# RWKV time mix: the up-projections of four token mixes issued on four 32-row strips in two rounds, later places for the tail

### Which function is being tuned?

```python
xa = _ln(x, ln1_w, ln1_b)
sx = jnp.concatenate([state[:, 1:2] - xa[:, :1], xa[:, :-1] - xa[:, 1:]], axis=1)
xxx = jnp.tanh((xa + sx * maa_x) @ maa_w1).reshape(b, l, 5, DM)
xxx = jnp.einsum('blfd,fde->blfe', xxx, maa_w2)          # the five up-projections
xm = xa[:, :, None] + sx[:, :, None] * (maa_stack + xxx) # the five mixes
xk, xw, xv, xr, xg = (xm[:, :, j] for j in range(5))
w = jnp.exp(-jnp.exp(time_decay + jnp.tanh(xw @ td_w1) @ td_w2))
r, k, v = xr @ Wr.T, xk @ Wk.T, xv @ Wv.T
g = jax.nn.silu(xg @ Wg.T)
# scan over the tokens, per head:
#   a = k_t[..., :, None] * v_t[..., None, :]
#   out = einsum('bhi,bhij->bhj', r_t, u * a + s);  s = a + w_t[..., :, None] * s
# tail: out is centred and scaled per head (mean, variance), * gn_w + gn_b, * g
```

### What was edited?

Four of the five up-projections (all that use `w2a`) are issued together: at half slot 2 for the first 256 features and at half slot 7 for the others, each time as four matmuls in a row that lie on different strips of 32 rows and write different banks. The fifth has its own place at half slot 10. The mixes are evicted at half slots 3, 5, 8, 9 and 11 (before 3, 4, 7, 16 and 20), into five buffers instead of three. The matmuls and evictions of v move from half slots 8 to 10 to 12 to 14; td2, r, the tail's variance and what follows it move by one to three half slots. The SyncE list isn't touched. Lines are shown without their first 16 blanks; context is left out.

```diff
--- before
+++ after
@@ -756,7 +756,7 @@
-mf = [tile(ctx, f"C_mix{i}", [P, KC, T]) for i in range(3)]
+mf = [tile(ctx, f"C_mix{i}", [P, KC, T]) for i in range(NMIX)]
...
@@ -778,7 +778,7 @@
-ORDER = (2, 1, 0, 3, 4)
+ORDER, MB = (2, 1, 0, 3, 4), FB + FA
...
@@ -877,16 +877,24 @@
-    def up(b, i, to, *freed):
-        f = ORDER[i]
-        w2, r = (w2a if f < 4 else w2b), slice(DM * (f % 4), DM * (f % 4) + DM)
+    def up_strips(b, c2, *freed):
+        for i in range(4):
+            PE.wait_ge(*freed[i])
+        for c in range(2):
+            m = 2 * c2 + c
+            for i in range(4):
+                r = slice(DM * ORDER[i], DM * ORDER[i] + DM)
+                ins = PE.matmul(MB[i][:, c * T:(c + 1) * T], w2a[r, 0, m * P:(m + 1) * P], tx_t[r, 0, :], start=True, stop=True)
+                if c == 1:
+                    ins.then_inc(*w2mm.inc())
+    def up_last(b, *freed):
...
-                ins = PE.matmul(to[c2][:, c * T:(c + 1) * T], w2[r, 0, m * P:(m + 1) * P],
-                                tx_t[r, f // 4, :], start=True, stop=True)
+                ins = PE.matmul(FA[c2][:, c * T:(c + 1) * T], w2b[0:DM, 0, m * P:(m + 1) * P], tx_t[0:DM, 1, :], start=True, stop=True)
...
@@ -904,7 +912,7 @@
-            PE.wait_ge(*(centred(2 * (c - 2) + 1) if c >= 2 else mixed(10 * c + 1)))
+            PE.wait_ge(*(mixed(10 * c + 5) if c < B else centred(2 * (c - 2) + 1)))
...
@@ -912,7 +920,7 @@
-            PE.wait_ge(*(centred(2 * (c - 2) + 2) if c >= 2 else mixed(10 * c + 2)))
+            PE.wait_ge(*(mixed(10 * c + 6) if c < B else centred(2 * (c - 2) + 2)))
...
@@ -929,51 +937,47 @@
         elif s == 2:
...
-            up(b, 0, FB, xa_made(2 * b + 1), xa_made(2 * b + 2))
-        elif s == 3:
-            up(b, 1, FA, tx(b + 1), tx(b + 1))
-        elif s == 6:
-            up(b, 2, FA, mixed(10 * b + 3), mixed(10 * b + 4))
-        elif s in (8, 9):
-            c2 = s - 8
-            PE.wait_ge(*added(NMIX * b + 1))
-            PE.wait_ge(*mixed(10 * b + 5 + c2))
+            up_strips(b, 0, xa_made(2 * b + 1), xa_made(2 * b + 2), tx(b + 1), tx(b + 1))
+        elif s == 7:
+            up_strips(b, 1, *[centred(2 * o + i + 1) if o >= 0 and i < 2 else mixed(10 * b + i + 1) for i in range(4)])
+        elif s == 10:
+            up_last(b, mixed(10 * b + 7), mixed(10 * b + 8))
+        elif s in (12, 13):
+            c2 = s - 12
+            PE.wait_ge(*added(NMIX * b + 2))
+            PE.wait_ge(*mixed(10 * b + 9 + c2))
...
         elif s == 11:
-            PE.wait_ge(*added(NMIX * b + 2))
-            PE.wait_ge(*(cv(2 * b) if b else mixed(10 * b + 1)))
+            PE.wait_ge(*added(NMIX * b + 1))
+            PE.wait_ge(*(cv(2 * b) if b else mixed(10 * b + 5)))
...
-        elif s == 13:
+        elif s == 14:
...
-                    PE.wait_ge(*(pv(2 * b) if b else mixed(10 * b + 2)))
+                    PE.wait_ge(*(pv(2 * b) if b else mixed(10 * b + 6)))
...
-        elif s == 15:
-            up(b, 3, FA, *[veps(2 * o + c2 + 1) if o >= 0 else v_made(2 * b + c2 + 1) for c2 in range(2)])
         elif s == 16:
...
-        elif s == 19:
-            up(b, 4, FA, mixed(10 * b + 7), mixed(10 * b + 8))
-        elif s in (21, 22):
-            c2 = s - 21
+        elif s in (22, 23):
+            c2 = s - 22
...
-            plain_T(FB[c2], wr, mf[0], c2).then_inc(*mmp.inc())
+            plain_T(FB[c2], wr, mf[3], c2).then_inc(*mmp.inc())
         elif s in (24, 25):
...
-            PE.wait_ge(*mixed(10 * b + 9 + c2))
-            plain_T(FA[c2], wg, mf[1], c2).then_inc(*mmp.inc())
+            PE.wait_ge(*(veps(2 * o + c2 + 1) if o >= 0 else v_made(2 * b + c2 + 1)))
+            plain_T(FA[c2], wg, mf[4], c2).then_inc(*mmp.inc())
         elif s == 30:
...
@@ -1003,7 +1007,7 @@
-        elif s == 12:
+        elif s == 15:
...
@@ -1016,7 +1020,7 @@
-        elif s == 18:
+        elif s == 19:
...
@@ -1041,10 +1045,10 @@
-            if 1 <= c <= B and s == 7:
-                coefficients(c - 1, 1)
...
+            if 1 <= c <= B and s == 8:
+                coefficients(c - 1, 1)
...
@@ -1081,8 +1085,8 @@
-        elif s in (9, 10):
-            c2 = s - 9
+        elif s in (13, 14):
+            c2 = s - 13
...
@@ -1094,7 +1098,7 @@
-        elif s == 14:
+        elif s == 15:
...
@@ -1130,20 +1134,20 @@
     def tail(b, s):
-        if s == 6:
+        if s == 7:
...
-        elif s == 15:
+        elif s == 16:
...
-        elif s == 16:
+        elif s == 18:
...
-        elif s == 20:
+        elif s == 21:
...
@@ -1165,19 +1169,18 @@
 def dve_program():
-    def mix(b, i):
-        f, bank = ORDER[i], FB if i == 0 else FA
-        if i >= 3:
-            DVE.wait_ge(*(mmp(8 * b + 2) if i == 3 else tdmm(b + 1)))
-        elif b:
-            DVE.wait_ge(*mmp(8 * b - 3 if i == 0 else 8 * b - 1 if i == 1 else 8 * b))
-        for c2 in range(2):
-            DVE.wait_ge(*w2mm(10 * b + 2 * i + c2 + 1))
-            for c in range(2):
-                m = 2 * c2 + c
-                ins = DVE.scalar_tensor_tensor(mf[i % 3][:, m, :], bank[c2][:, c * T:(c + 1) * T],
-                                               stack[:, KC * f + m:KC * f + m + 1], sx[:, m, :], ALU.add, ALU.mult)
-            ins.then_inc(*mixed.inc())
+    def mix(b, c2, i):
+        f = ORDER[i]
+        if b and c2 == 0:
+            DVE.wait_ge(*mmp(8 * b if i == 2 else 8 * b - 1))
+        DVE.wait_ge(*w2mm(10 * b + (4 * c2 + i + 1 if i < 4 else 9 + c2)))
+        bank = MB[i] if i < 4 else FA[c2]
+        for c in range(2):
+            m = 2 * c2 + c
+            ins = DVE.scalar_tensor_tensor(mf[i][:, m, :], bank[:, c * T:(c + 1) * T],
+                                           stack[:, KC * f + m:KC * f + m + 1], sx[:, m, :], ALU.add, ALU.mult)
+        ins.then_inc(*mixed.inc())
...
@@ -1219,8 +1222,9 @@
     def front(b, s):
         if s in MIX_AT:
-            mix(b, MIX_AT[s])
-        elif s == 23:
+            for c2, i in MIX_AT[s]:
+                mix(b, c2, i)
+        elif s == 24:
...
         elif s in (25, 26):
...
@@ -1274,23 +1278,23 @@
-        elif s == 13:
+        elif s == 16:
...
-        elif s == 16:
+        elif s == 18:
...
-        elif s == 19:
+        elif s == 20:
...
-    MIX_AT = {3: 0, 4: 1, 7: 2, 16: 3, 20: 4}
+    MIX_AT = {3: ((0, 0), (0, 1)), 5: ((0, 2), (0, 3)), 8: ((1, 0), (1, 1)), 9: ((1, 2), (1, 3)), 11: ((0, 4), (1, 4))}
...
@@ -1306,7 +1310,7 @@
-            if 1 <= c <= B and s == 8:
+            if 1 <= c <= B and s == 10:
...
@@ -1315,8 +1319,8 @@
 def pool_program():
...
-        POOL.wait_ge(*mixed(10 * b + 2 * i + 2))
-        POOL.tensor_tensor(mf[i % 3][:, :, :], mf[i % 3][:, :, :], xaT[:, :, 1:T + 1], ALU.add).then_inc(*added.inc())
+        POOL.wait_ge(*mixed(10 * b + (5 + i if i < 4 else 10)))
+        POOL.tensor_tensor(mf[i][:, :, :], mf[i][:, :, :], xaT[:, :, 1:T + 1], ALU.add).then_inc(*added.inc())
...
@@ -1346,7 +1350,7 @@
-    ADD_AT = {2: 0, 3: 1, 4: 2, 9: 3, 11: 4}
+    ADD_AT = {4: 1, 5: 0, 7: 2, 9: 3, 10: 4}
...
```

### Where does the old version spend its time?

The page is one execution under the profiler, slowest core; times in us unless marked ns, Lnnn a source line. Parts: engine busy times, 40 slices in busy tenths (PEclk is TensorE's granted clock), DMA queues, the critical chain, the costliest instruction groups (busy, mean ns, idle before and its releaser), DMA issues. The chain is left out here.

```text
span 4464.4 us, 68950 instructions
## 1 busy us (share of the span) xinstructions
PE 3963.3 (89%) x24992; PEld 3218.6 (72%) x24992; DVE 2571.6 (58%) x5804; ACT 1775.8 (40%) x4451; POOL 2505.8 (56%) x2090
## 2 busy tenths in 40 slices
PE   6899997899789998999987699878888887999999
PEld 5777775798566666666654588667777766899998
DVE  5666665343477778787786466556666663121211
ACT  4666664333122222222222333256666653333332
POOL 3666665111388888888888466547676771111110
PEclk8999999999788888898897799979999998999999
DMA  4444443322245445454444322244444423000000
GB/s 129 120 120 120 121 120 87 132 88 74 72 114 134 117 127 134 117 129 121 134 127 118 95 67 71 66 118 113 114 120 117 117 73 106 20 29 20 29 20 20
DMA packets 312931, 431.54 MB, mean 97 GB/s; under 512 B 69809, under 2 KB 217777, under 8 KB 312593
## 3 DMA queue, kind: packets, MB, share of 16 engines
q1 hardware_dynamic: 305680, 401.96, 34.3%
q0 software_dynamic: 6912, 25.17, 1.4%
HBM read 267.64 MB, written 58.72 MB: 73 GB/s over the span
## 5 line engine op out<-in xcount | busy, mean ns | idle before, releaser
L1326 POOL TENSOR_TENSOR C_V<-C_S,C_rT 128x1024 f32<-128x1024 f32 x256 | 551.7, 2155 | 134.0 <-DVE C_S L1262 133.9
L688 POOL TENSOR_SCALAR A_s<-A_s,A_rsum 128x256 f32<-128x256 f32 x512 | 467.4, 927 | 232.9 <-DVE A_rsum L661 231.2
L688 POOL TENSOR_SCALAR E_s<-E_s,E_rsum 128x256 f32<-128x256 f32 x512 | 471.2, 934 | 225.4 <-DVE E_rsum L661 225.1
L2000 DVE TENSOR_TENSOR F_hp_lo<-F_h,F_hp_hi 128x512 fp32r<-128x512 f32 x128 | 90.0, 704 | 464.5 <-ACT F_hp_hi L1965 464.5
L484 ACT ACTIVATE E_s<-E_s,E_smin 128x256 f32<-128x256 f32 x512 | 257.4, 504 | 207.9 <-DVE E_smin L575 198.6
L484 ACT ACTIVATE A_s<-A_s,A_smin 128x256 f32<-128x256 f32 x512 | 257.4, 504 | 206.5 <-DVE A_smin L575 196.1
L1262 DVE TENSOR_TENSOR_SCAN C_S<-bank,C_K 128x512 f32<-128x512 f32 x256 | 311.5, 1217 | 47.2 <-POOL C_K L1336 34.6
L1251 DVE TENSOR_TENSOR C_V<-C_V,vbank 128x1024 f32<-128x1024 f32 x256 | 308.6, 1206 | 13.2 <-DMA C_V<-act_vT 13.2
L1336 POOL TENSOR_TENSOR C_K<-C_V 128x508 f32<-128x508 f32 x256 | 275.5, 1076 | 50.0 <-DVE C_V L1251 49.9
L988 PE MATMUL bank<-C_V,C_gather 128*32 128x256 f32 x2048 | 186.3, 429 | 73.5 <-DVE C_yT L1270 49.0
L575 DVE CUSTOM_DVE_ANT_0 E_s<-vbank,E_mb 128x256 f32<-128x256 f32 x512 | 194.6, 417 | 65.8 <-PE vbank L374 65.7
(11 more groups left out here) (390 smaller groups left out, 12487.3 us busy)
## 6 DMA issues: line engine op xcount, KB each, us to landing
C_V<-act_vT SPq DMA_DIRECT2D x256, 512.0 KB
A_Qs<-A_QKp_hi SPq DMA_DIRECT2D x128, 128.0 KB, 2.5
A_Ks<-A_QKp_hi SPq DMA_DIRECT2D x128, 128.0 KB, 2.5
E_Ks<-E_QKp_hi SPq DMA_DIRECT2D x128, 128.0 KB, 2.5
E_Qs<-E_QKp_hi SPq DMA_DIRECT2D x128, 128.0 KB, 2.6
A_raw<-in_ctx SPq DMA_DIRECT2D x16, 512.0 KB, 4.0
A_whole<-in_xT SPq DMA_DIRECT2D x16, 512.0 KB, 5.2
A_Qs<-A_QKp_lo SPq DMA_DIRECT2D x64, 128.0 KB, 2.7
```

The lines of the kernel that those rows point to most:

```text
L688: POOL.tensor_scalar(sm[h % NS][:, t, :], sm[h % NS][:, t, :], rsum_t[:, t, h:h + 1], None, ALU.mult).then_inc(*normed.inc())
L1326: POOL.tensor_tensor(Vk[N % NV][:, :, :].rearrange("p j (t e) -> p j t e", e=2), Sx[N % NX][:, :, :, None].broadcast_to([P, JQ, TP, 2]), r ...
L2000: DVE.tensor_tensor(hp[n % NH][1][:, :, :], hf[n % 2][:, :, :], hp[n % NH][0][:, :, :].bitcast(F32), ALU.subtract).then_inc(*lo_h.inc())
```

### How fast was the old version?

| | value |
|---|---|
| median of 3 runs | 4469.55 us (4458.15 to 4477.59) |
| the profiled execution's own time | 4466.09 us |
| its span in the trace | 4464.4 us |
| mean granted TensorE clock | 0.929 |
| busy over the span | PE 3963.3 us (89%), DVE 2571.6 us (58%), POOL 2505.8 us (56%), ACT 1775.8 us (40%) |
| first to last mix on VectorE | 1154.4 to 2373.2 us |
| busy from 1200 to 2300 us, of 1100 us | PE 1003.22, PEld 699.87, DVE 870.90, ACT 273.24, POOL 939.48; granted clock 0.87 |

### Did it help?

New time over old: 1.0299, so slower.

The changed kernel takes 4599.64 us (median of 4 runs, 4585.67 to 4603.69), against 4466.33 us for the kernel before (median of 4 runs beside it): 133.3 us more, ratio 1.0299 with a 95% interval of 1.028 to 1.0318. It is slower by 3%, and outside the range that was given.

The account below looks back on a forecast made before the run. The prediction took the VectorE and GpSimd unit chain as the bound: plus 5.9 us at unit 10, minus about 4 us of later waits, gives plus 2 us a turn, plus 30 us over 15 turns: 4500 us, range 4415 to 4560.

Parts of the forecast that it names:

- plus 5.9 for the stall at unit 10: Time mix, VectorE at unit 10: load of V issues at 1727.7, lands at 1731.7, 5.9 us after its use before.
- about 4 that shorter waits later on would give back: Time mix, after unit 10: lighter half slots shorten later waits for VectorE, minus about 4 us a turn.
- TensorE would save 6 us a turn: TensorE in the time mix: side by side, strip matmuls fall from 78.7 to some 20 us in ten turns.
- little of it would lie on the path: Time mix: little of TensorE's 6 us a turn lies on the VectorE and GpSimd unit chain.
- V, and with it its stores, would come 9 us later: SyncE queue: v four half slots later, near 10 us, less time its add gains, taken as 9 us.
- the load would land 4.0 us after its issue: Load of V for unit 10: lands in the 4.0 us that a 512 KB load took elsewhere.
- The wait for the square root: VectorE's reciprocal: its 4.02 us wait, behind which GpSimd idled 3.58 us, should mostly go with a half slot more room.
- the load would be the stall that sets the end and not the decay or the variance: Follow-up forecast, variance evicted one half slot later: load for unit 10 still sets the end, time within 25 us of 4600 us.
- the strongest way to a gain: Time mix: stores or loads cost no wait, TensorE's saving counts in full, 4390 us; chance of over 0.5% faster 0.29.

### Why the direction was right and the size wrong

The main cause of the loss is a DMA queue. SyncE issues the 16 stores of V and the loads of V for the scan on one list. A turn scans 16 units, each of which takes two half slots of some 2.5 us. The change moves V's matmuls four half slots later, the stores wait for them, and the load for unit 10 waits behind the stores. VectorE then idles 7.2 to 9.4 us a turn at unit 10 (8.0 in the turn read), and 168.6 us in all for such loads, against 13.2 us before (17 us of the 168.6 fall in the last turn, which has no stores). With nothing changed but the stores' place on that list, behind three more loads, the changed kernel took 4433.1 us in place of 4599.6, and the wait was 8.4 us. With nothing changed in the kernel before but its stores held some 8 us longer, it took 4574.4 us, 103.6 us more.

The forecast added 2 us a turn: plus 5.9 for the stall at unit 10, minus about 4 that shorter waits later on would give back. Measured were 133.3 us over 15 turns, 8.9 us a turn. Both terms failed, the stall by more: moving the stores away gave back 11.1 us a turn where 5.9 were put, and the new lists without that stall gained 1.8 us a turn (27.5 us, with the stores at the same place in both kernels) where 4 were put.

Point by point:

- That TensorE would save 6 us a turn and that little of it would lie on the path: right on both. TensorE was busy 86 us less, 5.4 us a turn. With all four up-projections on one strip TensorE was busy 103.5 us longer, 6.5 us in each of 16 turns, and the kernel took only 5.5 us more, which is within its uncertainty. On the strips, the Trainium skill (TensorEngine Tiling (Array Packing), Key Properties) says that different tiles can load weights and multiply in parallel; the trace agrees: 16 matmul records took 1.14 us on four strips and 3.69 us on one at the same granted clock of 1.00, a factor of 3.2.
- That V, and with it its stores, would come 9 us later: right in what it did to the wait. The stores came 10.8 us later, counted from VectorE's product for unit 4, and VectorE came to unit 10 1.6 us later, so it reached unit 10 15.7 us after the first store before and 6.6 us after it now, 9.1 us less.
- That the load would land 4.0 us after its issue: wrong, and with it the term of the stall, the larger of the two that failed. The figure came from another 512 KB load in another layer. Here it landed 6.93 us after its issue, and 6.86 us in the kernel before with held stores; in one turn of the kernel before, unchanged, VectorE waited for it and it had taken 6.68 us. It isn't the stores ahead that make it long: with the stores moved behind three more loads, loads of V landed 6.6 to 7.0 us after issue with no store for 65 us ahead of them. The term was put at 5.9 us; with the measured landing, the measured 9.1 us of shift and the 7.6 us of store issue it is 8.0 us, which is the wait in the trace. The term also left out two waits on the same queue: 1.38 us in that turn for the load of the unit behind, which landed 4.14 us after the first, and the column that `shift` needs, 39.2 us in all where it cost 5.3, and 8.5 with the stores moved. The Trainium skill (DMA: Bandwidth & Descriptors, Queues, rings and completion order) says that on each DMA engine descriptors are consumed in ring order; the trace agrees in that the loads for units 10, 11 and 12, issued at 1776.8, 1777.5 and 1778.1, landed one after another at 1783.7, 1787.9 and 1792.0.
- That about 4 us a turn would be given back by shorter waits later on: wrong, the second step that failed. With the stores at the same late place in both kernels, so that neither had the stall, the new lists took 27.5 us less than the old ones, 1.8 us a turn. The wait for the square root did vanish (50.3 us before, none after), as forecast; the wait for the variance grew in its place from 36.7 to 111.3 us.
- That the load would be the stall that sets the end and not the decay or the variance: right. With the variance evicted one half slot later the changed kernel took 4591.1 us, and 4433.1 us with the stores behind three more loads as well; both times the wait moved to the decay with the time unchanged.
- That the strongest way to a gain was a queue that costs nothing, at 4390 us, because TensorE's saving would then count in full: wrong in its reason. The queue can be made to cost nothing, but only by moving the stores, and TensorE's saving didn't count even then. With the stores out of the way the change gains 0.8% against before (4433.1 us), of which 8 us is the store's place by itself. Hardly any of the other 27.5 us comes from TensorE's time, since giving the strips up cost 5.5 us. What in the new order gives it (lighter half slots behind unit 10, no wait for the square root) wasn't isolated; GpSimd's wait for the scan was 109.2 us over the span there, against 128.8 us in the kernel before with its stores at the same place, and the granted clock from 1400 to 2200 us was 0.91 against 0.88.

### What carries over to other kernels?

When a producer is moved later in a kernel whose engines run fixed lists, look at everything that stands behind its consumers on every list, the list of the DMA queue first: a store that waits for a late result holds up each load that follows it, needed sooner or not. Measure the lead of each such load (use minus issue) in the trace before; here it was 7.1 us of which landing takes 6.9, so there was nothing to give. Take the landing from a turn in which an engine did wait for that very load. Time saved on an engine that isn't waited for is worth what the engine that is waited for gets out of it, here 5.5 us for 103.5 us.

### What did the runs show of the hardware that wasn't expected?

- The load of V, 512 KB, landed 6.86 and 6.93 us after its issue right behind 16 stores, and 6.6 to 7.0 us after it with no store for 65 us, where the 512 KB loads of another layer took 4.0 us (4.2 in the trace after). Size alone doesn't give the landing. Why this load is slower wasn't tried; while loads of V alone were landing (1778.5 to 1783.7 us in the changed kernel) the DMA engines' mean busy share was 0.48.
- Two such loads issued 0.65 us apart landed 4.14 us apart (1783.72 and 1787.86), so a load right behind another one is later by that much, whatever its own issue.
- Issuing 16 stores took SyncE 7.3 to 8.7 us a turn, before and after the change, some 0.5 us each. That issue time alone is three half slots in which the queue can do nothing else.
- Four matmul strips of 32 rows gave a factor of 3.2 on rounds of eight matmuls in float32 (1.14 us against 3.69 us, both at a granted clock of 1.00), where the records follow one another 0.07 us apart on average and not 0.23.
